# Attention in a fused decoder block: the residual moved behind VectorE's unit 6, and unread products moved from unit 6 to the end of unit 7

## The chip, the cores and the metric

The kernel runs on one core of a Trainium2 chip. The metric is the device time of one execution in microseconds (us), given as the median of several runs. A core has five engines that each work through their own instructions in program order and meet at semaphores: TensorE (PE; its weight loads are listed as PEld), VectorE (DVE), ScalarE (ACT), GpSimd (POOL) and SyncE (SP), which issues the transfers.

## The reference

It is one decoder block with normalisation after each part, on `x` of 128 sequences x 64 rows x 128 channels:

```python
x = _layernorm(x + attention(x, Wq, bq, Wk, bk, Wv, bv, Wo, bo, sample_idx))
x = _layernorm(x + gated_experts(x, ctx_512, itok, proj_in, proj_out))   # 8 experts, hidden 256
x = _layernorm(x + routed_experts(x, Wr, Wg, Wu, Wd, Sg, Su, Sd))        # 16 experts, top 2, and a shared one
```

The change is in the attention. It has 16 heads of 8 channels. Of each head's 64 queries only 25 get their own output: those with the largest difference between the maximum and the mean of their scores over 35 sampled keys. The others get the mean of the values:

```python
M = QK_s.max(axis=-1) - QK_s.mean(axis=-1)          # scores against the 35 sampled keys
_, top_idx = jax.lax.top_k(M, U)                    # U = 25
attn = jax.nn.softmax(scores[top_idx], axis=-1)
out = V.mean(axis=2, keepdims=True) everywhere; out[top_idx] = attn @ V
return out @ Wo + bo
```

## The kernel before

The kernel runs three stages one after the other: attention, the gated experts, the routed experts. Attention handles the 128 sequences in 16 chunks of 8. A loop body for chunk c has eight units (u = 0 to 7), and does three things at a time: it scores and weighs chunk c, prepares chunk c+1 (projections, their split into parts that are stored to memory and read back spread over the partitions), and finishes chunk c-1 (choice of the queries, mixing, output projection, residual, normalisation). The order is written out by hand: each engine has its own loop over the units, and `SLOTS` says in which unit TensorE and ScalarE do which small job. In a job's name, "A" stands for preparing and "F" for finishing.

What one unit does, engine by engine:

- TensorE: the scores of the next unit (`score`, into `psS`), the transposes of the previous unit's probabilities (`turn`, into `psP`), and the product of the probabilities of the unit before that with the values (`weigh`, into `psO`). `turn(u)` needs ScalarE's exponential of unit u-1; `weigh(u)` needs ScalarE's copy of what `turn(u-1)` made.
- VectorE (`unit`): two reductions over the scores (L644, L645), then the subtraction of the maximum (L651, into `PR`) and the measure M (L653).
- ScalarE: a copy of `psP` to `PT` (L581, counts `turned_kept`), then the exponential of `PR` (L589, counts `probs`), and jobs.

The jobs that finish a chunk follow each other across the engines. In unit 5 TensorE turns the mixed heads (`F aT`, L434), ScalarE copies them (L558), and TensorE multiplies by `Wo` (`F y`, L438). In VectorE's unit 6 `finish_rows` adds the residual (L716) and takes the statistics (L722 to L728). GpSimd makes `rstd` and `shift` of them (L342, L344), and ScalarE, still in its unit 6, makes the normalised rows `x1s` (L595). TensorE turns these as the last job of its unit 7 (`F x1T`, L443). The first job of unit 0 of the next body is `F mT` (L425), which VectorE awaits before it picks queries (L674). In its unit 7 TensorE also does the first scores of the next chunk, which need its spread queries and keys.

`fill` (L462) issues products of two fp16 tiles into `psP` whose result nobody reads; they are overwritten by the next `turn`. It waits until ScalarE has copied what the previous `turn` left in `psP`:

```python
def fill(u, count):
    wait(pe, turned_kept, UNITS * c + u - 1)
    for _ in range(count):
        pe.matmul(psP..., QS..., QS..., start=True, stop=True)
```

`FILL[u]` says how many stand ahead of `turn(u)`, `FILL_FIRST[u]` how many at the start of unit u. In the last body two more stand ahead of each `turn`.

Of the kernel before, what the change touches and what calls it, by code (L numbers as in the profile page):

```python
# [35 lines left out]
def wait(engine, semaphore, value):  # L36

    if isinstance(value, int) and value <= 0:
        return
    engine.wait_ge(semaphore, value)  # L40
# [36 lines left out]
]  # L77


FILL = (0, 0, 0, 0, 0, 0, 2, 0)  # L80
FILL_FIRST = (0, 0, 0, 0, 0, 0, 0, 4)


ROUNDS = (NTOP + 7) // 8
# [45 lines left out]
def attention(nc, k, x, wq, bq, wk, bk, wv, bv, wo, bo, sample_idx, weights):  # L130

    with ExitStack() as ctx:
# [242 lines left out]
        def _(pe):  # L375
            def body(c, par, scores, prepare, finish):
# [92 lines left out]
                def turn(u):  # L469

                    g = UNITS * c + u - 1
                    fill(u, FILL[u % UNITS] + (2 if c == NCH - 1 else 0))
                    wait(pe, turned_kept, g)
# [22 lines left out]
                for u in range(UNITS):  # L496
                    first, early, late = (ATTENTION.now(u, prepare, finish and c < NCH, part) for part in SLOTS[u])
                    for name in first:
                        item(name)
                    if scores and FILL_FIRST[u]:  # L500
                        fill(u, FILL_FIRST[u])
                    if scores and u + 1 < UNITS:
                        score(c, u + 1, par)
                    if prepare and u + 1 == UNITS:
                        score(c + 1, 0, nxt)
                    if (scores and u >= 1) or (u == 0 and finish):
                        turn(u)
                    for name in early:
                        item(name)

                    if (scores and u >= 2) or (u < 2 and finish):
                        weigh(u)
                    for name in late:
                        item(name)

            run_bodies(pe, body)

        @block.scalar
# [85 lines left out]
        def _(dve):  # L604
# [30 lines left out]
            def body(c, par, scores, prepare, finish):  # L635
                nxt = prv = 1 - par
                finish = finish and c < NCH

                def unit(u, between=None):
                    s = psS[u % 2][:, :, 0:4 * SW].rearrange("p j (t k) -> p j t k", t=4)  # L640
                    dve.wait_ge(scored, UNITS * c + u + 1)
                    nm = nmax[:, u % 2].rearrange("p (j t a) -> p j t a", j=2, a=1)
                    sm = smax[:, u % 2].rearrange("p (j t a) -> p j t a", j=2, a=1)
                    own.add(dve.tensor_reduce(nm[:, :, :, 0], s[:, :, :, 0:L], X_AXIS, ALU.max, negate=True))  # L644
                    own.add(dve.tensor_reduce(sm[:, :, :, 0], s[:, :, :, L:L + NS], X_AXIS, ALU.max))  # L645
                    if between is not None:
                        between()
                    own.settle()
                    wait(dve, turned, UNITS * c + u - 1)
                    pr = PR[:, u % 2].rearrange("p (j t) l -> p j t l", j=2)  # L650
                    tt(pr, s[:, :, :, 0:L], nm.to_broadcast([P, 2, 4, L]), ALU.add).then_inc(shifted, 1)  # L651
                    m = M[par][:, 8 * u:8 * u + 8].rearrange("p (j t) -> p j t", j=2)
                    tt(m, sm[:, :, :, 0], s[:, :, :, SW - 1], ALU.subtract).then_inc(scores_read, 1)  # L653

                def low(name):
                    b, n = spare_bank(c, name)
                    dve.wait_ge(hi_made, 3 * (c + 1) + 1 + ("A q", "A k0", "A k1").index(name))
                    if name == "A q":
                        stt(qlo[:], spare[b][:].rearrange("p (b l) -> p b l", l=L), bqs[:, 0:1], qhi[:],
                            ALU.add, ALU.subtract).then_inc(emptied[b], 1)  # L660
                    else:
                        h = int(name[-1])
                        stt(klo[:, 4 * h:4 * h + 4], spare[b][:, 0:4 * SW].rearrange("p (b s) -> p b s", s=SW),
                            bkc[:, 0:1], khi[:, 4 * h:4 * h + 4], ALU.add, ALU.subtract).then_inc(emptied[b], 1)

                def took(name):
                    b, n = spare_bank(c, name)
                    dve.wait_ge(filled[b], n)
                    return spare[b], emptied[b]

                def take_measures():

                    bank, done = took("F mT")
                    dve.tensor_copy(top0[:, 0:L], bank[:, 0:L]).then_inc(done, 1)  # L674

                def choose(first, last):

                    for r in range(first, last):
                        src = top1 if r else top0
                        if r == 0:  # L680
                            b, n = spare_bank(c, "F mT")
                            dve.wait_ge(emptied[b], n)
                        own.settle()
                        own.add(dve.max(mx8[:], src[:]))
                        own.settle()
                        own.add(dve.match_replace(top1[:], mx8[:], src[:], -BIG))
                    if last == ROUNDS:
                        own.settle()
                        ts(chosen[:], top1[:, 0:L], -BIG, None, ALU.is_le).then_inc(chosen_made, 1)

                def take_choice():
                    bank, done = took("F sel")
                    dve.tensor_copy(selT[:], bank[:, 0:L]).then_inc(done, 1)

                def divide():

                    dve.wait_ge(out_read, TC * c)
                    wait(dve, normed, c - 1)
                    dve.reciprocal(rden[:], O9[prv][:, :, :, HD]).then_inc(divided, 1)

                def mix():

                    b, n = spare_bank(c, "F sel")
                    dve.wait_ge(emptied[b], n)
                    dve.wait_ge(normed, c)
                    dve.wait_ge(vm_spread, 32 * c)
                    mask = selT[:].bitcast(U32).rearrange("p (h a) -> p h a", a=1).to_broadcast([P, TC * H, HD])
                    dve.copy_predicated(att[prv][:].rearrange("p t (h d) -> p (t h) d", d=HD), mask,
                                        onorm[:].rearrange("p t h d -> p (t h) d")).then_inc(mixed, 1)

                def residual():
                    bank, done = took("F y")

                    dve.wait_ge(xb_made, c)

                    tt(y[:], bank[:].rearrange("p (t d) -> p t d", t=TC), xb[prv][:], ALU.add).then_inc(done, 1)  # L716

                def variance():
                    b, n = spare_bank(c, "F y")
                    dve.wait_ge(emptied[b], n)  # L720
                    for t in range(TC):
                        own.add(dve.bn_stats(stats[:, t], y[:, t]))  # L722
                    own.settle()
                    for t in range(TC):
                        own.add(dve.bn_aggr(mv[:, t], stats[:, t]))
                    own.settle()
                    tt(nmean[:], mv[:, :, 0:1], k.minus_one[:], ALU.mult).then_inc(var_made, 1)
                    tt(vare[:], mv[:, :, 1:2], k.eps[:], ALU.add).then_inc(var_made, 1)  # L728

                def finish_rows():  # L730
                    residual()
                    variance()

                for u in range(UNITS):
                    if scores:
                        unit(u, finish_rows if finish and u == 6 else None)
                    elif finish and u == 6:
                        finish_rows()
                    if finish and u == 0:
                        take_measures()  # L740
                        choose(0, 1)
                    if finish and u == 1:
                        choose(1, ROUNDS)
                    if prepare and u == 2:
                        low("A q")
                        low("A k0")
                    if prepare and u == 3:
                        low("A k1")
                    if finish and u == 3:
                        divide()  # L750
                    if finish and u == 4:
                        take_choice()
                        mix()
                if own.n:
                    own.restart()

            run_bodies(dve, body)


# [932 lines left out]
```

## Time and profile before

| what | value |
|---|---|
| time before, median of 3 runs | 1245.42 us (1242.15 to 1245.88) |
| time of the profiled execution | 1246.55 us |
| its span, from first to last instruction | 1244.8 us |
| mean granted TensorE clock | 0.963 of full speed |
| busy share of the span: PE, DVE, ACT, POOL | 89%, 80%, 56%, 38% |

Times in the rows are us from the span's start. A row of a timeline has the start, the busy time, the engine, the line, the operation, the tile written and the tiles read, the shapes and the count of instructions that were merged; square brackets tell how long the engine stood idle before it and which instruction released it. A row of the windows has a stretch, its length, the busy time of each engine with the count of instructions, the granted clock of TensorE, the mean busy share of the DMA engines, and GB/s. TensorE's durations are those of pipelined instructions, so the pitch of two that follow each other is shorter than the duration of one.

### The profile page before, as it was taken

What the parts mean: (1) busy time and instruction counts of PE and PEld (TensorE: products, weight loads), DVE (VectorE), ACT (ScalarE), POOL (GpSimd) and SP (SyncE); (2) the same over time, 40 slices, a digit from 0 to 9 for tenths busy, and PEclk for the clock granted to TensorE, in tenths of its full rate; (3) what the DMA queues carried; (4) which work ended last, traced back from release to release, by engine and by line L of the source; (5) the groups of instructions that cost most, each with busy time, mean ns of one, the idle gap of its engine ahead of it and who ended that gap; (6) DMA issues with size and microseconds to landing.
All of it is one profiled execution on the core that took longest, in us unless ns stands there. A gap on an engine that the chain in (4) does not pass through costs nothing. (4 is left out here: it accounts for less than half of the span.)

```text
span 1244.8 us, 26265 instructions
## 1 busy us (share of the span) xinstructions
PE 1107.6 (89%) x9170; PEld 835.1 (67%) x9170; DVE 998.2 (80%) x2545; ACT 692.9 (56%) x1350; POOL 477.3 (38%) x437
## 2 busy tenths in 40 slices
PE   4898988888988689999999999899779999999996
PEld 2566766666666466667666776667557777777774
DVE  2678898889889688888888888887548988989886
ACT  2467677767667435454445544445435566665664
POOL 1122232222223246565665665556412223232332
PEclk8789899999899889999999999999979999999998
DMA  4445554554464143333333333332054554455541
GB/s 123 131 129 170 154 156 140 169 151 144 151 176 136 39 147 105 107 100 95 104 95 100 101 116 121 107 102 88 11 132 131 137 132 134 133 137 140 131 135 26
DMA packets 121268, 150.47 MB, mean 121 GB/s; under 512 B 31792, under 2 KB 74672, under 8 KB 121136
## 3 DMA queue, kind: packets, MB, share of 16 engines
q1 hardware_dynamic: 121136, 148.79, 41.7%
q8 instruction: 73, 1.20, 0.4%
q14 instruction: 59, 0.48, 0.1%
HBM read 113.80 MB, written 34.93 MB: 119 GB/s over the span
## 5 line engine op out<-in xcount | busy, mean ns | idle before, releaser
L951 POOL TENSOR_TENSOR hl<-hg,hh 128x512 fp32r<-128x512 f32 x176 | 236.9, 1354 | 190.2 <-ACT hh L1089 189.3
L1089 ACT CAST hh<-hg 128x512 fp32r<-128x512 f32 x256 | 157.1, 619 | 212.9 <-DVE hg L1182 212.5
L1182 DVE SCALAR_TENSOR_TENSOR hg<-psH,gs 128x512 f32<-128x512 f32 x256 | 173.1, 681 | 47.4 <-PE psH L1053 43.0
L1520 ACT ACTIVATE sg<-psgate 128x512 f32<-128x512 f32 x144 | 85.7, 595 | 89.1 <-PE psup L1481 88.4
L1060 PE MATMUL psOut<-hh,Wouth 128*128 128x512 f32 x256 | 110.6, 432 | 27.1 <-POOL hl L951 13.3
L1460 POOL TENSOR_TENSOR hl<-hg,hh 128x512 fp32r<-128x512 f32 x48 | 66.6, 1387 | 166.7 <-ACT hh L1527 164.8
L1566 DVE TENSOR_TENSOR tu<-sg,cwb 128x512 f32<-128x512 f32 x128 | 93.8, 733 | 43.8 <-issue 24.9
L581 ACT COPY PT<-psP 128x512 f32<-128x512 f32 x128 | 74.7, 584 | 94.7 <-PE psP L476 94.6
L1527 ACT CAST hh<-hg 128x512 fp32r<-128x512 f32 x144 | 88.6, 615 | 33.8 <-DVE hg L1569 33.8
L1051 PE MATMUL psH<-XTh,Winh 128*128 128x512 f32 x256 | 106.7, 417 | 0.0
L1053 PE MATMUL psH<-XTh,Winl 128*128 128x512 f32 x256 | 101.6, 397 | 0.0
L1061 PE MATMUL psOut<-hh,Woutl 128*128 128x512 f32 x256 | 101.1, 395 | 0.0
L644 DVE TENSOR_REDUCE nmax<-psS 128x8 f32<-128x512 f32 x128 | 86.4, 675 | 18.3 <-PE psS L457 18.3
L1062 PE MATMUL psOut<-hl,Wouth 128*128 128x512 f32 x256 | 101.0, 395 | 0.0
L1052 PE MATMUL psH<-XTl,Winh 128*128 128x512 f32 x256 | 100.7, 393 | 0.0
L476 PE MATMUL psP<-ident,PR 128*128 128x128 f32 x512 | 85.0, 290 | 14.6 <-ACT PR L589 14.2
L490 PEld LDWEIGHTS psO<-VB,PT 128*64 128x64 f32 x2048 | 73.3, 142 | 31.5 <-issue 30.2
L1060 PEld LDWEIGHTS psOut<-hh,Wouth 128*128 128x128 f32 x256 | 47.9, 187 | 67.4 <-POOL hl L951 33.8
L651 DVE TENSOR_TENSOR PR<-psS,nmax 128x512 f32<-128x512 f32 x128 | 88.4, 690 | 3.9
L1569 DVE TENSOR_TENSOR hg<-tu,psup 128x512 f32<-128x512 f32 x128 | 87.9, 687 | 4.4
L589 ACT ACTIVATE PR<-PR 128x512 f32<-128x512 f32 x128 | 81.0, 633 | 12.8 <-DVE PR L651 12.6
L490 PE MATMUL psO<-VB,PT 128*64 128x18 f32 x2048 | 85.6, 217 | 1.9 <-ACT O9b L572 0.7
(225 smaller groups left out, 2562.7 us busy)
## 6 DMA issues: line engine op xcount, KB each, us to landing
gs<-gate_rows SPq DMA_DIRECT2D x128, 256.0 KB, 4.1
cwb<-cw_rows SPq DMA_DIRECT2D x256, 128.0 KB, 3.1
KS<-k_parts SPq DMA_DIRECT2D x64, 200.0 KB, 4.3
QS<-q_parts SPq DMA_DIRECT2D x64, 128.0 KB, 2.9
xr<-x_rows SPq DMA_DIRECT2D x32, 256.0 KB, 2.9
k_parts<-khi SPq DMA_DIRECT2D x32, 200.0 KB, 2.3
k_parts<-klo SPq DMA_DIRECT2D x32, 200.0 KB, 2.3
x_rows<-x2s SPq DMA_DIRECT2D x17, 256.0 KB, 2.0
```

The costliest lines, as they stand in the source:

```text
L490: last = pe.matmul(psO[L * b2:L * b2 + L, 18 * (4 * jp + q):18 * (4 * jp + q + 1)], PT[:, v % 2, q, L * b2:L * b2 + L], VB[:, vp, 2 * t + ...
L951: pool.tensor_tensor(hl[:, u % 4], hg[:, u % 4], hh[:, u % 4].bitcast(F32), ALU.subtract).then_inc(lo_made["gpsimd"], 1)
L1051: pe.matmul(bank[:], Wih[:, u], XTh[:, chunk], start=True, stop=False)
L1052: pe.matmul(bank[:], Wih[:, u], XTl[:, chunk], start=False, stop=False)
L1053: pe.matmul(bank[:], Wil[:, u], XTh[:, chunk], start=False, stop=True).then_inc(hidden, 1)
L1060: pe.matmul(o[:], Woh[:, v], hh[:, n], start=(v == 0), stop=False)
L1061: pe.matmul(o[:], Wol[:, v], hh[:, n], start=False, stop=False)
L1062: pe.matmul(o[:], Woh[:, v], hl[:, n], start=False, stop=(v == U1 - 1)).then_inc(added, 1)
L1089: act.copy(hh[:, u % 4], hg[:, u % 4]).then_inc(hi_made, 1)
L1182: stt(hg[:, u % 4], psH[g % HELD][:], 0.0, gs[:, u // 2], ALU.max, ALU.mult).then_inc(gated, 1)
L1527: act.copy(hh[:, ring(par if j else prv, v)], hg[:, v % 3]).then_inc(hi_made, 1)
L1566: own.add(tt(tu[:, w % 2], weighted, cwb[:, w % WEIGHTS2], ALU.mult))
```

## The change

`unit` no longer takes a function to call between its reductions and its subtraction: VectorE does the whole of unit 6 and then `finish_rows`. On TensorE the two unread products ahead of `turn(6)` are gone, and eight new ones stand behind `weigh(7)`, ahead of the job `F x1T`. They call `fill(8, 8)`, which waits for `turned_kept` to reach 8c + 7.

```diff
-FILL = (0, 0, 0, 0, 0, 0, 2, 0)
+FILL = (0, 0, 0, 0, 0, 0, 0, 0)
 FILL_FIRST = (0, 0, 0, 0, 0, 0, 0, 4)
+FILL_LAST = (0, 0, 0, 0, 0, 0, 0, 8)
...
                     if (scores and u >= 2) or (u < 2 and finish):
                         weigh(u)
+                    if scores and FILL_LAST[u]:
+                        fill(u + 1, FILL_LAST[u])
                     for name in late:
                         item(name)
...
-                def unit(u, between=None):
+                def unit(u):
...
                     own.add(dve.tensor_reduce(sm[:, :, :, 0], s[:, :, :, L:L + NS], X_AXIS, ALU.max))
-                    if between is not None:
-                        between()
                     own.settle()
...
                     if scores:
-                        unit(u, finish_rows if finish and u == 6 else None)
-                    elif finish and u == 6:
+                        unit(u)
+                    if finish and u == 6:
                         finish_rows()
```

## Rows read from the trace of the kernel before

**Rows 1.** the page's slices: TensorE's granted clock, tenths.

```profile
PEclk8789899999899889999999999999979999999998
```

**Rows 2.** windows, one body each, columns as told above.

```profile
54.40:80.10 25.70, 24.41 (x314) 18.32 (x312) 17.77 (x56) 12.32 (x26) 2.96 (x3) 0.70 0.47 134
80.11:105.68 25.57, 23.93 (x389) 17.31 (x389) 21.50 (x64) 17.69 (x36) 6.63 (x8) 0.93 0.50 149
105.68:131.34 25.66, 23.32 (x357) 17.27 (x356) 21.40 (x64) 16.52 (x35) 6.63 (x8) 0.87 0.50 148
...
179.65:203.80 24.15, 21.47 (x372) 15.82 (x371) 21.39 (x64) 16.94 (x35) 6.62 (x8) 1.00 0.52 156
...
300.40:326.20 25.80, 23.46 (x357) 17.40 (x356) 21.38 (x64) 16.52 (x35) 6.24 (x7) 0.87 0.49 145
```

**Rows 3.** TensorE's timeline over one body.

```profile
158.62 0.63 PE L443 MATMUL spare<-ident,x1s 128*128 128x128 f32 x4 [0.59 <-ACT x1s L595]
...
166.33 0.63 PE L476 MATMUL psP<-ident,PR 128*128 128x128 f32 x4 [0.42 <-ACT PR L589]
...
171.72 0.33 PE L430 MATMUL spare<-ident,chosen 64*64 64x64 f32 x4 [0.45 <-ACT VB L550]
...
174.24 0.63 PE L476 MATMUL psP<-ident,PR 128*128 128x128 f32 x4 [0.42 <-ACT PR L589]
...
176.12 1.13 PE L438 MATMUL spare<-Wo,attT 128*128 128x128 f32 x8 [0.24 <-ACT attT L558]
...
179.20 1.04 PE L466 MATMUL psP<-QS 128*128 128x512 f16 x4
180.47 0.37 PE L457 MATMUL psS<-KS,QS 32*64 32x100 f16 x16 [0.24 <-DMA KS<-k_parts]
...
181.53 0.65 PE L490 MATMUL psO<-VB,PT 128*64 128x18 f32 x16
182.77 0.63 PE L443 MATMUL spare<-ident,x1s 128*128 128x128 f32 x4 [0.59 <-ACT x1s L595]
```

**Rows 4.** VectorE's timeline, units 6 and 7 of the same body.

```profile
175.34 0.44 DVE L645 TENSOR_REDUCE smax<-psS 128x8 f32<-128x280 f32 x1
177.29 0.69 DVE L716 TENSOR_TENSOR y<-spare,xb 128x512 f32<-128x512 f32 x1 [1.51 <-PE spare L438]
...
179.41 0.15 DVE L728 TENSOR_TENSOR vare<-mv,eps 128x4 f32<-128x4 f32 x1
179.48 0.68 DVE L651 TENSOR_TENSOR PR<-psS,nmax 128x512 f32<-128x512 f32 x1
```

**Rows 5.** GpSimd's timeline, the same body.

```profile
180.74 0.20 POOL L344 TENSOR_TENSOR shift<-nmean,rstd 128x4 f32<-128x4 f32 x1
```

**Rows 6.** ScalarE's timeline, the same body.

```profile
178.56 0.59 ACT L581 COPY PT<-psP 128x512 f32<-128x512 f32 x1 [1.88 <-PE psP L476]
180.20 0.63 ACT L589 ACTIVATE PR<-PR 128x512 f32<-128x512 f32 x1 [1.06 <-DVE PR L651]
180.98 1.65 ACT L595 ACTIVATE x1s<-y,shift,rstd 128x128 f32<-128x128 f32 x4
182.53 0.56 ACT L581 COPY PT<-psP 128x512 f32<-128x512 f32 x1
```

**Rows 7.** TensorE's timeline, six unread products in the last body.

```profile
419.15 1.47 PE L466 MATMUL psP<-QS 128*128 128x512 f16 x6
420.49 0.63 PE L476 MATMUL psP<-ident,PR 128*128 128x128 f32 x4
```

**Rows 8.** TensorE's timeline, two unread products at the lower clock.

```profile
129.35 1.03 PE L466 MATMUL psP<-QS 128*128 128x512 f16 x2
130.18 1.06 PE L476 MATMUL psP<-ident,PR 128*128 128x128 f32 x4
```

**Rows 9.** TensorE's timeline, start of the body after chunk 0's.

```profile
54.13 0.48 PE L425 MATMUL spare<-ident,M 64*64 64x64 f32 x4
```

**Rows 10.** ScalarE's timeline, end of chunk 0's body.

```profile
53.26 0.59 ACT L581 COPY PT<-psP 128x512 f32<-128x512 f32 x1 [5.27 <-PE psP L476]
```

## The prediction

> **What bounds the kernel now.** I read the clock line of the page first: TensorE mostly has its full clock, with a few weaker slices [rows 1]. Then the windows, cut from one `rstd` to the next, so that each holds one body of the attention loop. Ten bodies take 24.15 or 24.16 us at clock 1.00 (0.99 in one; one row of them stands), the four in which the clock sank take 1.42 to 1.65 us more [rows 2]. So the loop is a fixed cycle, and the question is which order of work sets its 24.15 us.
>
> The timelines of one body answer it. On TensorE the stretch from `F x1T` (158.62) to the end of `F y` is dense: 158.62 to 177.25, 18.6 us, in which the waits of 0.2 us or more are 0.42, 0.45, 0.42 and 0.24, each on a ScalarE result whose input TensorE itself had just made [rows 3]. From `F y` the path leaves TensorE: VectorE's residual at 177.29 and its statistics, until the last of them at 179.41 has ended (179.56) [rows 4], GpSimd's `rstd` and `shift`, until 180.94 [rows 5], ScalarE's four `x1s` from 180.98 to 182.63 [rows 6], and `F x1T` of the next round at 182.77, after 0.59 us of waiting [rows 3]. That closes the ring: 18.6 us on TensorE, 5.5 us over the other engines. Whatever delays `F x1T` against `x1s` lengthens every body.
>
> **The change, part by part.**
>
> *The residual stands behind unit 6.* VectorE ends unit 6's reductions at 175.78 and then waits 1.51 us for `F y` [rows 4]. With the change it subtracts the maxima first (0.68 us, and a short instruction for the measure, inside that wait), is free again at about 176.5, and still meets `F y` at 177.25. So `y`, `vare`, `shift` and `x1s` keep their times: gain on the ring zero. Cover for the moved subtraction: the wait of 1.51 us; were it gone, the move would put 0.7 us ahead of the residual. What does come earlier is unit 6's input to the exponential, 176.5 instead of 180.16. Its exponential is then bound by ScalarE's order (the copy of unit 5's turned probabilities comes first) and runs at about 178.6, not 180.20 [rows 6]. Unit 7 on VectorE ends 0.7 us sooner. Neither is waited for by `x1s`, which starts at 180.98 because `shift` ends at 180.94: zero again.
>
> *The two products of unit 6 go.* `turn(6)` comes 2 x 0.22 = 0.44 us earlier, and so do ScalarE's copy and the four products after it. The first score of the next chunk behind them then waits for the spread keys, as it already does at 180.47 for 0.24 us [rows 3], and the products end in `x1s` anyway. Zero on the ring.
>
> *Eight products between `weigh(7)` and `F x1T`.* They look as if they filled the 0.59 us that TensorE waits there [rows 3]. But `fill(8)` overwrites `psP`, so it waits for `turned_kept` 8c+7: ScalarE's copy of what `turn(7)` put there. ScalarE takes its work in program order, and that copy stands behind `x1s`: it runs at 182.53 and ends at 183.09 [rows 6]. Earlier products or an earlier `turn(7)` don't help, since the copy waits for `x1s`, and `x1s` for `shift`. Behind the waiting first product stand `F x1T`, `F mT` and all of the next body.
>
> So, per body: the copy ends at 183.09; TensorE follows such a copy 0.05 us later (178.56 + 0.59 = 179.15, products at 179.20 [rows 3, 6]), first product at 183.14. One product costs 0.223 us: six ran from 419.15 to 420.49 [rows 7]. Eight take 1.79 us, so `F x1T` stands at 184.93 instead of 182.77: **+2.16 us**. By the Trainium skill, page "TensorE: Matmul & The Clock Gate", section "Back-to-back issue gap", a sustained stream of 512-column products runs at some 131 ns each, by which eight would take 1.05 us and a body would grow by 1.42 us, an estimate of 21 us for fifteen bodies; the row of six at 0.223 us decides against that here.
>
> Is the delay made up before the next `F y`? The four waits in the 18.6 us sum to 1.53 us [rows 3], but each is a short round trip TensorE to ScalarE and back, which moves along with TensorE. VectorE, free earlier, then waits longer for `F mT`. I take nothing back; the other bound is all 1.53 us, which would leave 0.63 us per body.
>
> Fifteen bodies (chunks 1 to 15) have the `x1s` step: 15 x 2.16 = 32.4 us. Chunk 0 has none; there the copy ends at 53.26 + 0.59 = 53.85 and `F mT` came at 54.13 [rows 9, 10]. Products from 53.90 put it at 55.69 at full clock (+1.56) or, at the 0.415 us per product that the lower clock gives (two from 129.35 to 130.18 [rows 8]), at 57.22 (+3.09). The clock is low there [rows 2]; but work after it may find the clock higher sooner, so I take the middle, 2.3 us. Sum: 34.7 us. The stages after attention have no edit and move along.
>
> *The clock.* A body with a drop costs about 1.5 us more now [rows 2]. The changed body has eight dense products more, but also a longer hole ahead of them: with the score at about 180.4, `weigh(7)` ends near 181.9 (it now follows the score's start by 1.7 us, of which 0.2 are waiting [rows 3]), and TensorE stands still until 183.14, some 1.2 us instead of 0.59. The trace has no such hole at this place; between four drops saved (-6.1 us, the sum of the excesses in [rows 2]) and a drop in every second body, I take about one drop more, +1.5 us.
>
> The profiled execution took 1246.55 us, 1.75 us more than its span, and 1.1 us more than the median of 1245.42. 1246.55 + 34.7 + 1.5 = 1282.8; against the median, **1282 us**.
>
> **The rivals.**
>
> *The clock pays back.* The added products hold TensorE at 2.4 GHz in every body, and all four drops go: 1245.4 + 34.7 - 6.1 = 1274 us. For it: the drops begin where TensorE does short products with waits between. Against: the products stand at another place in the body than the two full drops that the windows show, and a hole of 1.2 us is new. Chance 0.13.
>
> *The clock gets worse.* The hole before the products brings the lower clock in every second body, and the products then run at 0.415 us: a drop costs 1.5 us as now and 8 x (0.415 - 0.223) = 1.5 us besides. Four more such bodies than now, and the present four dearer: 4 x 3.1 + 4 x 1.5 = 18 us, so 1298 us. For it: longer waiting and fewer columns around `weigh(7)`. Against: ten bodies with 0.59 us of waiting there show no drop at all. The Trainium skill, same page, section "A second HAM failure mode: psum-queue depth-cycling", says that frequent short pauses between groups of products can make the clock swing between its two levels; the ten bodies at 1.00 with five pauses each [rows 2, 3] speak for the opposite here, and by them the time would be the 1280 us of the sum without drops added. Chance 0.19.
>
> *The delay is absorbed in part.* All 1.53 us of waits between `F x1T` and `F y` take it up: 15 x 0.63 + 2.3 = 12 us, 1257 us. Against: each of these waits is local. Chance 0.04.
>
> *The other side: VectorE's order sets the cycle.* VectorE has 21.4 us of work in 24.15 [rows 2]. If its pass, and not the ring through `x1s`, set the body, then 0.7 us per body of its waiting, and no more, would go: 15 x 0.7 = 10.5 us, 1235 us. It decides if the eight products end before VectorE wants `F mT`, that is, if they may start 2.2 us before ScalarE's copy, near 181.0. Against: the wait in `fill` forbids it. Chance 0.02.
>
> **How the numbers follow.** The sum as it stands: 0.62, with its own range 1276 to 1288 (chunk 0's two ends and a drop more or less). The range goes from 1270, below the clock's full payback, to 1298, its worse case; what is left out is the absorbed and the other case and the far end of the worse clock. Measurements of this kernel can't tell less than about 0.3% (3.7 us) from no change: slower 0.97 (the first four cases, less 0.01 for an absorption that goes further than its bound), the same that 0.01, faster 0.02 (the other side).
>
> **What would show it.** The changed profile should have a body of about 26.3 us at full clock; ScalarE's copy behind `x1s` as the releaser of eight products, back to back over 1.8 us; `F x1T` right behind them with no wait on `x1s`; VectorE waiting some 2.5 to 3 us for `F mT`, and 0.8 us instead of 1.5 for `F y`; unit 6's exponential about 1.6 us earlier than now against `x1s`. The stages after attention should last as long as before. The prediction is wrong if `F y` to `x1s` becomes shorter, if the products begin before `x1s` ends, or if the body's low-clock stretches become many more or vanish.

## The result, and the profile after

The change makes the kernel 3% slower: 1283.22 us (1282.25 to 1284.41, 4 runs) against 1245.65 us (1242.15 to 1248.44, 4 runs), a ratio of 1.0304 with a 95% interval of 1.0276 to 1.0331. The forecast was 1282 us, in a range of 1270 to 1298. The profiled execution took 1284.41 us, with a span of 1282.6 us and a mean granted clock of 0.961.

The windows from `rstd` to `rstd` come first, with the columns of [rows 2].

```profile
77.43:105.07 27.64, 24.21 (x377) 16.77 (x376) 21.51 (x64) 16.95 (x35) 6.63 (x7) 0.94 0.47 137
105.07:131.24 26.17, 22.76 (x377) 16.42 (x376) 21.60 (x64) 16.95 (x35) 6.61 (x8) 1.00 0.49 145
...
159.08:186.84 27.76, 24.35 (x377) 16.83 (x376) 21.60 (x64) 16.96 (x35) 6.61 (x7) 0.94 0.46 134
...
214.83:241.00 26.17, 22.76 (x377) 16.41 (x376) 21.60 (x64) 16.97 (x35) 6.61 (x8) 1.00 0.48 145
...
432.18:456.68 24.50, 21.76 (x339) 14.58 (x339) 19.60 (x61) 12.98 (x27) 6.23 (x8) 0.93 0.14 42
```

Two lengths stand out. Four of the thirteen bodies up to 432.18 take 26.17 us at clock 1.00, 2.02 us more than the 24.15 of before. The other nine take 27.6 to 28.0 us at clock 0.94 (before, the same thirteen stretches held three bodies at a lower clock). The second thing to see is the first stamp: the first `rstd` comes at 77.43, where it came at 80.11 before [rows 2].

TensorE in a body at full clock (timeline; it answers to [rows 3]):

```profile
211.30 1.13 PE L439 MATMUL spare<-Wo,attT 128*128 128x128 f32 x8 [0.24 <-ACT attT L561]
...
213.99 1.04 PE L467 MATMUL psP<-QS 128*128 128x512 f16 x4
216.28 0.37 PE L458 MATMUL psS<-KS,QS 32*64 32x100 f16 x16 [1.25 <-issue]
...
217.16 0.65 PE L491 MATMUL psO<-VB,PT 128*64 128x18 f32 x16
218.33 1.90 PE L467 MATMUL psP<-QS 128*128 128x512 f16 x8 [0.52 <-ACT PT L584]
220.07 0.60 PE L444 MATMUL spare<-ident,x1s 128*128 128x128 f32 x4
```

ScalarE, GpSimd and VectorE in the same body (they answer to [rows 4 to 6]), one fence for each engine:

```profile
213.83 0.63 ACT L592 ACTIVATE PR<-PR 128x512 f32<-128x512 f32 x1
216.16 1.65 ACT L598 ACTIVATE x1s<-y,shift,rstd 128x128 f32<-128x128 f32 x4 [1.69 <-POOL shift L345]
217.72 0.56 ACT L584 COPY PT<-psP 128x512 f32<-128x512 f32 x1
```

```profile
215.92 0.20 POOL L345 TENSOR_TENSOR shift<-nmean,rstd 128x4 f32<-128x4 f32 x1
```

```profile
212.47 0.69 DVE L717 TENSOR_TENSOR y<-spare,xbb 128x512 f32<-128x512 f32 x1 [0.72 <-PE spare L439]
...
214.59 0.15 DVE L729 TENSOR_TENSOR vare<-mv,eps 128x4 f32<-128x4 f32 x1
...
220.98 0.22 DVE L675 COPY top<-spare 128x64 f32<-128x64 f32 x1 [2.45 <-PE spare L426]
```

Read them along the ring. `F y` ends at 212.43, the statistics at 214.74, `shift` at 216.12, `x1s` at 217.81: 5.38 us, as before (177.25 to 182.63 [rows 3, 6]). Unit 6's exponential (213.83) is long done, and ScalarE stands idle for 1.69 us until `shift`: the earlier subtraction bought nothing. Then ScalarE's copy runs to 218.28, TensorE's products start 0.05 us behind it, released by that copy, and take 1.74 us, 0.218 us each. `F x1T` follows at once, and VectorE waits 2.45 us for `F mT`.

Where the span's 37.8 us come from, by the stamps of `rstd` in both traces:

| stretch | before, us | after, us | difference |
|---|---|---|---|
| start to the first `rstd` (in chunk 1's body) | 80.11 | 77.43 | -2.7 |
| thirteen bodies, at the length of one at full clock | 13 x 24.15 | 13 x 26.17 | +26.3 |
| what their low-clock stretches add (3 bodies before, 9 after) | 4.6 | 14.5 | +9.9 |
| from there to the `rstd` in chunk 15's body, the last | 20.50 | 24.50 | +4.0 |
| from there to the end | 825.6 | 825.9 | +0.3 |

The stamps show fourteen sets of eight products. The fifteenth, of chunk 15's body, is in the last line: from that body's `rstd` to the first one of the next stage it is 49.8 us before and 51.5 after, +1.7, and the rest of the span is 1.4 us shorter. Of the +4.0 us in the line above it some 2.0 are the products at full clock and some 2.0 the lower clock (0.93).

What a low-clock body looks like now, as windows over the eight products and over the rest of one body:

```profile
162.59:165.92 3.33, 3.33 (x9) 1.26 (x10) 0.11 (x2) 0.47 (x1) 0.00 (x0) 0.51 0.53 123
165.92:186.84 20.92, 19.27 (x333) 14.34 (x331) 18.16 (x56) 14.31 (x29) 4.17 (x4) 1.00 0.51 152
```

In this body the clock falls to 1.2 GHz where the products start and is back at 2.4 GHz when they end. So the products are what pays: 3.33 us instead of 1.74, 1.6 us, which is the whole difference between 27.8 and 26.17 us.

### The profile page after: what moved, and what is told of

The parts are those of the page before. It is cut to its first block and busy times, and to the rows that moved or that the text cites. A ratio compares the mean times of both kernels' runs of the same rounds, so it can differ in the third digit from the quotient of the medians.

```text
span 1282.6 us, 26457 instructions
## 1 busy us (share of the span) xinstructions
PE 1132.2 (88%) x9266; PEld 839.8 (65%) x9266; DVE 1000.2 (78%) x2545; ACT 692.8 (54%) x1350; POOL 477.4 (37%) x437
## 5 line engine op out<-in xcount | busy, mean ns | idle before, releaser
L1061 PE MATMUL psOut<-hh,Wouth 128*128 128x512 f32 x256 | 110.6, 432 | 26.3 <-DVE hl L1190 12.6
L1190 DVE TENSOR_TENSOR hl<-hg,hh 128x512 fp32r<-128x512 f32 x80 | 67.8, 847 | 22.8 <-ACT hh L1090 22.8
```

The source lines that it names most:

```text
L1061: pe.matmul(o[:], Woh[:, v], hh[:, n], start=(v == 0), stop=False)
```

## The experiments

Twelve kernels ran. All times are medians; each ratio is against runs of the kernel before on the same chip, whose medians there were 1243.1 to 1244.1 us. A ratio and its interval rest on all the runs, so it can differ a little from the quotient of the two medians.

**Parts of the change alone.** The first takes out the eight products and keeps the rest:

```diff
-FILL_LAST = (0, 0, 0, 0, 0, 0, 0, 8)
+FILL_LAST = (0, 0, 0, 0, 0, 0, 0, 0)
```

> The changed kernel without its eight products behind weigh(7): the residual stands behind unit 6, and unit 6's two products are gone. Theory (ring): the whole loss comes from the eight products, which wait for ScalarE's copy behind x1s; without them a body takes 24.15 us again, and the time is 1242 to 1249 us, within 0.3% of the kernel before, the rest being how many bodies meet the lower clock. Rival (keys): the spread keys land later against F y (0.6 to 2.1 us of waiting ahead of the next chunk's first score in the changed kernel), and the move or the missing products of unit 6 are the cause: about 1250 to 1262 us. Rival (clock): the holes that the move leaves bring the lower clock in ten bodies of fifteen, at 1.6 us each: about 1258 us, without any product behind weigh(7).

Measured: 1262.64 us, ratio 1.0142 (1.0113 to 1.0171). Windows of three bodies of its profiled execution:

```profile
153.36:179.07 25.71, 22.95 (x365) 17.69 (x364) 21.52 (x64) 16.65 (x35) 6.60 (x8) 0.87 0.49 148
204.11:228.26 24.15, 21.05 (x369) 15.62 (x368) 21.53 (x64) 16.83 (x35) 6.60 (x8) 1.00 0.55 158
327.30:357.91 30.61, 27.03 (x369) 19.83 (x368) 21.89 (x64) 17.27 (x35) 6.21 (x7) 0.78 0.42 124
```

Half of the ring theory holds: a body at full clock is back at 24.15 us. The other half fell. The time is not that of before: without any product behind `weigh(7)` the kernel loses 1.4%, in bodies at the lower clock that cost 0.8 to 6.5 us. The rival of the clock is right that there is such a cost without any product behind `weigh(7)`; whether the move makes it, or the two products taken out of unit 6, the two kernels after the next tell.

The second adds the eight products to the kernel before and changes nothing else (the same two lines in TensorE's loop as in the change).

> The kernel before with the eight products behind weigh(7) added, and nothing else changed: the residual stays inside unit 6, and unit 6 keeps its two products. Theory (ring): the copy stands behind x1s here too, so a body at full clock takes 26.2 us and the time is 1275 to 1286 us, as for the changed kernel. Rival (clock): the holes of the moved order make most of the loss; here the hole ahead of the products is 0.9 us instead of some 1.2, so fewer bodies drop: below 1272 us.

Measured: 1285.32 us, ratio 1.0328 (1.0315 to 1.0341). Of its thirteen full bodies five take 26.16 to 26.24 us and eight take 27.7 to 28.1, much as in the changed kernel. The products alone make the loss of the whole change. The parts don't add up: this kernel keeps unit 6's two products and loses as much as the changed one (ratios 1.0328 and 1.0304), with about as many bodies at the lower clock.

Which of the two other parts lowers the clock in the first of these? One kernel has the move alone (the edit is to the changed kernel):

```diff
-FILL = (0, 0, 0, 0, 0, 0, 0, 0)
+FILL = (0, 0, 0, 0, 0, 0, 2, 0)
-FILL_LAST = (0, 0, 0, 0, 0, 0, 0, 8)
+FILL_LAST = (0, 0, 0, 0, 0, 0, 0, 0)
```

> The residual behind unit 6, and nothing else: unit 6 keeps its two products, and none stand behind weigh(7). The kernel with the move and without unit 6's products took 1262.64 us, 18 us more than before, all of it in bodies at the lower clock (its clean bodies take 24.15 us). Theory A (the missing products lower the clock): with them back the time is that of before, 1241 to 1248 us. Theory B (the move does it, by making unit 6's and unit 7's work come earlier and the waits longer): 1255 us or more.

The other is the kernel before with `FILL` all zero:

```diff
-FILL = (0, 0, 0, 0, 0, 0, 2, 0)
+FILL = (0, 0, 0, 0, 0, 0, 0, 0)
```

> The kernel before without unit 6's two products, the residual still inside unit 6. Theory A: slower by the lower clock, 1252 to 1265 us, with clean bodies of 24.15 us. Theory B: as before, 1241 to 1248 us.

Measured: the move alone 1244.79 us, ratio 1.0013 (1.0000 to 1.0026); without unit 6's two products 1254.13 us, ratio 1.0111 (1.0056 to 1.0166). Theory A holds: the move of the residual is neutral, and without the eight products two unread ones of 0.22 us each were worth 11 us by the medians. Two neighbouring windows of the kernel without them, and TensorE's timeline where the second one's low stretch begins:

```profile
178.53:202.69 24.16, 21.09 (x369) 15.63 (x368) 21.40 (x64) 16.93 (x35) 6.62 (x7) 1.00 0.51 153
202.69:232.97 30.28, 26.98 (x369) 19.80 (x368) 22.43 (x64) 17.39 (x35) 6.66 (x8) 0.77 0.44 129
```

```profile
204.65 0.39 PE L457 MATMUL psS<-KS,QS 32*64 32x100 f16 x16 [1.76 <-DMA KS<-k_parts]
204.96 1.12 PE L476 MATMUL psP<-ident,PR 128*128 128x128 f32 x4
206.01 1.05 PE L490 MATMUL psO<-VB,PT 128*64 128x18 f32 x16
206.99 1.12 PE L443 MATMUL spare<-ident,x1s 128*128 128x128 f32 x4
```

TensorE had waited 1.76 us for the spread keys; the transposes behind that run at half clock (1.12 us where they take 0.66), and so does the dense first part of the next body: by windows of 1 us the clock is 0.50 until about 218.5. So this drop costs 6 us.

**The wait, apart from the clock.** The eight products were written to the tile that unit 7 has used, so that they wait for VectorE's unit 7 and not for ScalarE's copy:

```diff
-                        fill(u + 1, FILL_LAST[u])
+                        free_fill(FILL_LAST[u])
...
+                def free_fill(count):
+                    pe.wait_ge(scores_read, UNITS * c + UNITS)
+                    for _ in range(count):
+                        pe.matmul(psS[1][:, 0], QS..., QS..., start=True, stop=True)
```

> The changed kernel with the eight products written to the psS tile that unit 7 has used, so that they wait for VectorE's unit 7 and not for ScalarE's copy behind x1s. Theory (ring): they run from the end of weigh(7), overlap the wait for x1s, and put F x1T at some 0.9 us later than before (weigh(7) ends 0.9 us ahead of F x1T, eight products take 1.8 us), in place of 2.1: bodies of 24.7 to 25.1 us at full clock, 1252 to 1264 us in all. Rival (the products themselves): eight products on TensorE cost their 1.8 us wherever they stand: 1272 to 1280 us.

Measured: 1277.65 us, ratio 1.0250 (1.0219 to 1.0280). The wait for the copy is gone: the products start at 190.22, right behind `weigh(7)` (started at 189.64). But of the price this run tells nothing. Neither body in the windows shown is clean:

```profile
187.98:214.38 26.40, 25.10 (x376) 18.57 (x374) 21.52 (x64) 17.05 (x36) 6.61 (x7) 0.88 0.48 144
214.38:243.09 28.71, 27.31 (x379) 19.55 (x378) 21.63 (x64) 17.18 (x36) 6.61 (x7) 0.82 0.46 133
```

All thirteen full bodies have one of three lengths, 26.8, 26.4 or 28.7 us, in turn; in three neighbours the clock is 0.82 to 0.88. The 24.7 to 25.1 us expected at full clock were not to be seen, and the rival's number came out with the lower clock in it, which the rival doesn't name.

So the clock had to be held first. Products were put where TensorE waits anyway, in the kernel before (which gets the change's two lines in TensorE's loop for it) and in the changed one:

```diff
 kernel before:
-FILL = (0, 0, 0, 0, 0, 0, 2, 0)
+FILL = (0, 0, 2, 0, 0, 2, 2, 0)
+FILL_LAST = (0, 0, 0, 2, 0, 0, 0, 0)
 changed kernel:
-FILL = (0, 0, 0, 0, 0, 0, 0, 0)
-FILL_FIRST = (0, 0, 0, 0, 0, 0, 0, 4)
-FILL_LAST = (0, 0, 0, 0, 0, 0, 0, 8)
+FILL = (0, 0, 2, 0, 0, 2, 0, 0)
+FILL_FIRST = (0, 0, 0, 0, 0, 0, 0, 9)
+FILL_LAST = (0, 0, 0, 2, 0, 0, 0, 8)
```

> The kernel before with six more products in a body, where TensorE waits anyway: two ahead of turn(2) and of turn(5) (0.42 us of waiting each) and two behind weigh(3), ahead of F sel (0.45 us). Theory (the low clock comes of those waits, where its two full drops in the trace of before begin): every body takes 24.2 us, and the time is 1237 to 1242 us. Rival (which bodies drop is set elsewhere, or the products cost what they take, 0.44 us at each place): 1244 us or more, up to 1262.

> The changed kernel with products in its waits: two ahead of turn(2) and turn(5), two behind weigh(3), and nine instead of four at the start of unit 7, where it waits for the spread keys; the eight behind weigh(7) stay. If the ring through the copy behind x1s costs 2.0 us a body by itself, without the lower clock, every body takes 26.1 to 26.3 us and the time is 1264 to 1273 us. Rival: the loss is one of the clock alone, and with the clock held the time comes near 1245 us. Or the added products don't hold the clock: 1280 us and more.

Measured: the kernel before with them 1249.18 us, ratio 1.0039 (1.0012 to 1.0065): a miss. Ten bodies take 24.16 to 24.18 us, so the six products are free there, as expected, but two bodies lose 4.4 us each:

```profile
175.42:203.97 28.55, 27.21 (x378) 19.33 (x377) 22.03 (x64) 17.15 (x35) 6.66 (x8) 0.82 0.46 133
228.14:252.31 24.17, 22.74 (x378) 16.16 (x377) 21.74 (x64) 16.95 (x35) 6.29 (x8) 1.00 0.54 155
```

In the trace of before, the drop of the body from 300.40 begins at `turn(5)`, at 319.4; here the two begin behind `F x1T`, at about 179.3 and 377.2, where this kernel still waits for the keys (0.70 and 0.27 us) and for `x1s` (0.29 and 0.59 us) just before. The changed kernel with them took 1268.80 us, ratio 1.0205 (1.0177 to 1.0233), in the range expected:

```profile
76.70:102.90 26.20, 25.11 (x388) 17.25 (x387) 21.61 (x64) 16.96 (x35) 6.62 (x8) 1.00 0.50 145
207.67:233.86 26.19, 25.08 (x388) 17.21 (x387) 21.58 (x64) 16.95 (x35) 6.61 (x8) 1.00 0.48 145
390.95:417.13 26.18, 25.07 (x388) 17.21 (x387) 21.58 (x64) 16.96 (x35) 6.22 (x7) 1.00 0.45 133
```

All thirteen bodies take 26.18 to 26.22 us. So the eight products cost their 2.03 us in every body with no lower clock to help them, and by the two ratios (1.0304 and 1.0205) some 12 us of the changed kernel's time were the clock's: eleven more unread products in a body made it faster. On this held kernel two tests of the ring follow: two products instead of eight, and ScalarE's copy ahead of `x1s`.

```diff
-FILL_LAST = (0, 0, 0, 2, 0, 0, 0, 8)
+FILL_LAST = (0, 0, 0, 2, 0, 0, 0, 2)
```

> The changed kernel held at full clock as before, with two products behind weigh(7) instead of eight. Theory (ring: copy behind x1s, then the products at 0.218 us each): F x1T comes 6 x 0.218 = 1.3 us sooner, a clean body takes 24.9 us, the time is 1247 to 1252 us. If it is the products alone that count (2 x 0.22), 24.6 us; if the wait for the copy alone, 26.2 us.

```diff
-                    if (scores and u >= 1) or (u == 0 and finish):
+                    if u == 7 and scores and finish:
+                        rows()
+                    elif (scores and u >= 1) or (u == 0 and finish):
...
-                    if u == 6 and finish and c < NCH:
+                    if u == 6 and finish and scores:
+                        keep(7)
+                    elif u == 6 and finish and c < NCH:
...
```

Here `rows()` makes `x1s`, and `keep(u)` is ScalarE's copy of unit u.

> The changed kernel held at full clock, all eight products in place, but ScalarE copies what turn(7) made ahead of x1s. Theory (ring): the products start behind weigh(7), 0.6 us sooner than behind x1s, and run beside x1s, which starts 1.4 us later; F x1T stands 0.6 us sooner: a clean body of 25.5 to 25.7 us, 1257 to 1262 us. Rival (the copy's place doesn't matter): 26.2 us, 1269 us.

Measured: two products 1252.79 us, ratio 1.0059 (1.0039 to 1.0079); the copy first 1264.27 us, ratio 1.0151 (1.0128 to 1.0174). One window of each, the first of two products, the second of the copy first:

```profile
280.24:305.12 24.88, 23.85 (x382) 16.65 (x381) 21.60 (x64) 16.95 (x35) 6.22 (x7) 1.00 0.50 151
```

```profile
234.50:260.03 25.53, 25.07 (x388) 17.20 (x387) 21.57 (x64) 16.96 (x35) 6.23 (x7) 1.00 0.49 146
```

Both bodies have the length that the ring gives, and neither that of a rival (24.6 or 26.2 us; 26.2 us). Eight products 26.18 us, two 24.88, none 24.16 (the row of the last kernel below): 0.217 us for each product, and 0.3 us for the copy behind which they wait. With the copy first, TensorE's timeline has the products right behind `weigh(7)`:

```profile
236.60 0.65 PE L491 MATMUL psO<-VB,PT 128*64 128x18 f32 x16
237.35 1.90 PE L467 MATMUL psP<-QS 128*128 128x512 f16 x8
239.09 0.60 PE L444 MATMUL spare<-ident,x1s 128*128 128x128 f32 x4
```

The same eight products, and 0.65 us less a body: that much of the price is the place of the copy. The other 1.4 us remain, because 1.74 us of products don't fit into the wait for `x1s`, which is 0.38 us in the held kernel without them. The times lie 0.8 and 2.3 us above the expectations' upper ends. In the last kernel seven bodies take 25.6 to 27.1 us, and not by the clock, which is 1.00 in the longest three. There the first score of unit 7 still waits for the spread keys, and this wait is no longer covered by one for the copy behind `x1s`: waits of 1.47, 0.84 and 0.53 us stand in bodies of 27.06, 26.44 and 26.13 us, each of them 25.53 and the wait to 0.1 us.

**Towards a faster kernel.** Chunk 0's products alone, in the kernel before, with `FILL_LAST` as in the change:

```diff
+                    if scores and c == 0 and FILL_LAST[u]:
+                        fill(u + 1, FILL_LAST[u])
```

> The kernel before with the eight products behind weigh(7) in chunk 0's body alone. The prediction's step: they cost 1.6 to 3.1 us there: 1247 to 1249 us. What the changed trace suggests: the first statistics are reached 2.7 us earlier than before, since the products bring the full clock back some 6 us sooner: 1240 to 1244 us. A third way: the later bodies only meet the clock at other moments, and the difference is within 0.3%.

Measured: 1243.76 us, ratio 1.0004 (0.9988 to 1.0019): no difference to be measured, the third way. The time also lies inside the second way's range, so it excludes only the first. And the held kernel without the eight products, then with them in chunk 0 alone:

```diff
 first:
-FILL_LAST = (0, 0, 0, 2, 0, 0, 0, 8)
+FILL_LAST = (0, 0, 0, 2, 0, 0, 0, 0)
 second:
-                    if scores and FILL_LAST[u]:
+                    if scores and FILL_LAST[u] and (u != 7 or c == 0):
```

> The changed kernel with products in its waits (two ahead of turn(2) and turn(5), two behind weigh(3), nine at the start of unit 7), and without the eight behind weigh(7). If those eight cost 2.0 us a body and the others hold the clock as they did with them, every body takes 24.2 us and the time is 1235 to 1241 us, below the kernel before by 0.3 to 0.6%. Rival: the eight were part of what held the clock; without them a drop falls near unit 7, where the kernel before with six more products lost 4.4 us in each of two bodies: 1245 to 1252 us.

> The same with the eight products behind weigh(7) in chunk 0's body alone. The changed kernel and the held one reached chunk 1's statistics 2.7 and 3.4 us earlier than the kernel before. If the eight products of chunk 0 do that: 2 to 4 us below the kernel without them, 1232 to 1238 us. Rival: the other products do it, and the eight cost 1.7 us there: 1236 to 1243 us.

Measured: 1243.31 us, ratio 0.9991 (0.9976 to 1.0005), and 1242.23 us, ratio 0.9980 (0.9965 to 0.9995). Both expected ranges miss the first, and the time lies between them. The first `rstd` of the two, one fence each:

```profile
80.87 1.03 POOL L343 TENSOR_TENSOR rstd<-vare,minus_half 128x4 f32<-128x4 f32 x1 [8.35 <-DVE vare L729]
```

```profile
77.47 1.03 POOL L343 TENSOR_TENSOR rstd<-vare,minus_half 128x4 f32<-128x4 f32 x1 [8.34 <-DVE vare L729]
```

It comes 3.4 us sooner with chunk 0's eight products, the only difference between the two kernels. But 0.9 of that stands before the products run: the first score of chunk 1 starts at 53.20 and at 52.30. From that score on it is 27.7 and 25.2 us, 2.5 us less. These are single executions: the two held kernels with eight products everywhere, whose programs are the same up to there, have their first `rstd` at 76.70 and 78.92. In the second one's trace twelve of the thirteen full bodies take 24.16 to 24.22 us; one of them:

```profile
246.72:270.88 24.16, 23.36 (x380) 16.43 (x379) 21.57 (x64) 16.83 (x35) 6.22 (x7) 1.00 0.54 155
```

Its profiled execution took 1239.80 us, but its median is 2.4 us above that and only 1.1 us below the kernel without those products, inside its rival's range; why its other executions are slower stays open, as only one is traced. It has the lowest median here, 0.2% below the one before, less than the 0.3% that the prediction set as its bound.

## Why the prediction was right, and where its steps were not

The time was right: 1283.2 us against 1282. The mechanism of the main step is shown, and its size was nearly right. That the time came out to 1 us is luck: two other steps, the clock and chunk 0, were wrong by 10 and 5 us in opposite directions. One of the prediction's own signs of being wrong also came: the body's low-clock stretches became many more, nine of thirteen in place of three.

- *The ring and the eight products* (+2.16 us a body, fifteen times): right, 2.02 us measured at full clock. The products start 0.05 us behind the copy and cost 0.218 us each, as said; the 0.1 us less lies in TensorE's long stretch, 18.53 us instead of 18.63. The runs with two products, and with the copy first, show that it is the wait behind `x1s` and the count that make the price. The bodies with two and with eight products give 0.217 us for each. The Trainium skill, page "TensorE: Matmul & The Clock Gate", section "Back-to-back issue gap", has some 131 ns a product in a sustained stream; the trace doesn't agree, and the measurement decides.
- *Nothing is made up before `F y`*: right but for that 0.1 us; 2 us show in each body.
- *The move of the residual is worth zero*: right, 1.0013 for the move alone.
- *Unit 6's two products are "zero on the ring"*: true of the ring (24.15 us without them), wrong of the time. Taking them out alone costs 1.1% by the lower clock, and no term of the sum stood for that. It did no harm to the sum, since beside the eight products the two are worth nothing that could be measured: the kernel that keeps both is no faster than the changed one.
- *The clock* ("about one drop more, +1.5 us"): mis-sized. Nine of thirteen bodies are low instead of three, +9.9 us, and the last body besides, some 2.0 more. (The prediction counted four drops; the first of them, from 54.40, is no stretch from `rstd` to `rstd`, and lies ahead of the thirteen.) This was the rival of the worse clock, which expected a drop in every second body. It came with the stated count and more, but its price of 3.1 us was twice too high: the drop covers the products and ends with them, so only their doubling (1.6 us) is paid. That short pauses make the clock swing was set aside on the ten clean bodies of before [rows 2]. The kernel without unit 6's products shows how little that rested on: without two products a body, seven of thirteen are low instead of three. The Trainium skill, page "TensorE: Matmul & The Clock Gate", section "A second HAM failure mode: psum-queue depth-cycling", says that frequent short pauses between groups of products can make the clock swing between its two levels. That kernel's trace agrees: the clock goes from 1.00 to 0.50 and back in the body from 202.69, around which the longest wait of TensorE is 1.76 us. Which of the pauses starts a drop in the changed kernel is not shown; filling several of them at once held the clock.
- *Chunk 0* (+2.3 us): wrong in sign in the trace. The products ran there mostly at the lower clock, as forecast, but the full clock was back sooner behind them: at 60 to 64 us it is 1.00 after and 0.57 before. One window of four us each, after and then before:

```profile
60.00:64.00 4.00, 3.69 (x60) 2.31 (x59) 3.76 (x16) 2.82 (x6) 0.06 (x1) 1.00 0.01 4
```

```profile
60.00:64.00 4.00, 4.00 (x26) 2.15 (x21) 1.93 (x5) 1.61 (x3) 0.97 (x1) 0.57 0.01 4
```

  The first `rstd` came 2.7 us earlier. So it is in the other traces: in all six kernels with these eight products the clock of 60 to 64 us is 1.00, and the first `rstd` comes at 76.7 to 79.0 us; in the six with none there it is 0.50 to 0.81, and 78.4 to 80.9 us. (The kernel with the products in another tile has clock 1.00 there too, but its first `rstd` at 79.3.) In the time of a whole run no gain could be measured (ratio 1.0004). The prediction named this ("work after it may find the clock higher sooner") and did not follow it.

So against the forecast's +36.2 us stood -5.0 us on chunk 0, -2.4 on the fifteen bodies (30.0 instead of 32.4), -1.4 behind attention and +10.4 of clock (11.9 instead of 1.5): together the 37.8 us of the span, and the sum hid it. The step about the score that "waits for the spread keys, as it already does at 180.47 for 0.24 us" was short too: after, TensorE stands still for 0.6 to 2.1 us ahead of that score, which by the code waits for the spread queries and keys (the row calls it issue). So most of the hole that the prediction put at 1.2 us ahead of the products stands ahead of the score, 1.25 us at 216.28, and 0.52 are left ahead of the products. The cover behind `x1s` held in most bodies; in one (186.84 to 214.83) `turn(7)` came so late that ScalarE's copy waited 0.5 us for it.

## What to carry to other kernels

Before work is put into a wait, look up what that work waits for itself, and where its releaser stands in its own engine's order: here the gap of 0.6 us was real, but the products could start only after it had closed, and pushed the ring by their whole length. Products that nobody reads can have a value, through the clock; in a body of this loop they paid only where they ran inside a wait. Judge them by two numbers, the length of a body at full clock and how many bodies are not. And hold the clock before reading a mechanism out of a median: the kernel with products in another tile could not be read at all, while the held ones gave the price of the eight products to a few hundredths of a microsecond.

## What the runs showed of the hardware that was not expected

- Two products of 0.22 us a body, on nothing's path, changed the time by 1.1% (ratio 1.0111; the medians are 1254.1 and 1243.1 us). Bodies at full clock kept their 24.15 us, so it is the granted clock alone.
- Filling one hole did not hold the clock. The kernel with products in another tile had no hole behind `weigh(7)` and still went through the lengths 26.8, 26.4 and 28.7 us in turn, thirteen bodies long, at a mean clock of 0.82 to 0.88 in three neighbours. Why it falls into such a turn is not shown.
- What a stretch of low clock costs depends on its length and on what it covers: 1.6 us for the 3.3 us over the eight products; 1.65 us for some 6.8 around `F aT` and `F y` in the body from 300.40 [rows 2], where the ring then leaves TensorE; 4.4 and 6.1 us for some 10 and 14 over the dense start of a body.
